# Attention in turns: one ring of six PSUM banks, four scores and then a quad of maxima

## The chip, the cores and the metric

The kernel runs on all 8 cores of one Trainium2 chip in one launch. Each core takes one image of the batch of four (two cores share an image: both compute its attention layer, and each the second layer for half of the pixels). The cores don't exchange data. The metric is the device time of the slowest core in microseconds. TensorE, VectorE, ScalarE, GpSimd and SyncE (SP) are the engines of a core; PSUM has 8 banks, each holding 128 x 512 fp32 values.

## The reference

Layer 0 is area attention on a group-normed image of 256 channels and 64 x 64 pixels, with a 7 x 7 depthwise convolution of the values; layer 1 is a deformable 3 x 3 convolution. Cut to what matters here:

```python
qkv = _bn(_conv(x, qkv_w), ...)                 # 1x1 convolution
# 4 areas of 1024 pixels, 8 heads of 32 channels
attn = jnp.einsum('bhdn,bhdm->bhnm', q, k) * scale
attn = jax.nn.softmax(attn, axis=-1)
out = jnp.einsum('bhdm,bhnm->bhdn', v, attn)
pe = _bn(_conv(v_img, pe_w, pad=3, groups=C), ...)
y = out + pe
x = x + _bn(_conv(y, proj_w), ...)
x = x + deformable_conv(_gn(x), ...)            # layer 1
```

## The kernel before

The attention part is one block in which every engine runs a program of its own, written out by hand; semaphores join them. The work is cut into 8 **units**: 4 areas times 2 groups of 4 heads. A unit has 16 **steps** (2 halves `c` of the 1024 queries, 8 key tiles `t` each). A step is four score matmuls (one per head, 98 rows, fp16, `scores`), four exponentials on ScalarE into `probs` (`pr`, a ring of `RP` = 6 steps), and P.V (`weigh`, four fp32 matmuls in column tiles into the bank `acc`). The scores carry the row maximum as two extra rows (`max_rows` writes them into `q_stack`), so the maxima of a unit have to be known before its first score. They come from 64 cheaper score matmuls per unit (`max_pair`: 32 rows, a row tile per head), each reduced on VectorE (`max_chunk`, 512 elements), run ahead of the unit that uses them.

The order on TensorE is set by **slots**, 32 a unit, two a step: score, a pair of maxima of a later unit, score, and then what the slot's number names: a Q/K projection tile of the unit two ahead (`QK_SLOT`, six matmuls), P.V of the step before (odd slots), the denominators (`DEN_SLOT`), a quad of the 7 x 7 convolution (`CONV_AT`: 5, 7, 7, 7, 7, 7, 14 and 10 quads in the eight units, `conv_quad`). Scores use a ring of two PSUM banks (`ering`), maxima one of three (`mring`); `wbank` serves Q/K tiles, denominators and the transpose of the maxima; `pconv` gathers four quads of the convolution before ScalarE copies it out.

GpSimd adds up `probs` of four steps at a time into `psum` (`add`, 2048 elements each, 12 a unit), and TensorE sums two such totals per half over the partitions (`denominators`). VectorE turns the result, takes the reciprocal, turns it back and multiplies the P.V sum with it (`divide`, parts 0 to 3; part 3 is line 802, `yo * dnm`, both in SBUF). SP issues all the transfers of this block in an order of slots too: rows of the maxima, stacks of Q and K, the convolution's weights (`load_toe`, 1 MB a quad into one of two buffers), results.

## Time and profile before

| | us |
|---|---|
| runs: median of 3 (lowest, highest) | 1045.63 (1043.67, 1100.76) |
| span of the profiled execution, slowest core (7) | 1041.8 |
| spans of the cores | 1009.5 to 1041.8 |
| attention units, core 7 | 98.9 to 661.6 |
| projection and second layer, core 7 | 661.6 to 1041.8 |

A span runs from a core's first instruction to its last; the time of a run also holds what lies around it. The time of the profiled execution itself isn't listed apart from its span; the median of the runs is 3.8 us above that span and the lowest 1.9. Core 7's mean granted TensorE clock is 0.906, the other cores' 0.914 to 0.938.

### The profile page before, as it was taken

What the parts mean: (1) busy time and instruction counts of PE and PEld (TensorE: products, weight loads), DVE (VectorE), ACT (ScalarE), POOL (GpSimd) and SP (SyncE); (2) the same over time, 40 slices, a digit from 0 to 9 for tenths busy, and PEclk for the clock granted to TensorE, in tenths of its full rate; (3) what the DMA queues carried; (4) which work ended last, traced back from release to release, by engine and by line L of the source; (5) the groups of instructions that cost most, each with busy time, mean ns of one, the idle gap of its engine ahead of it and who ended that gap; (6) DMA issues with size and microseconds to landing.
All of it is one profiled execution on the core that took longest, in us unless ns stands there. A gap on an engine that the chain in (4) does not pass through costs nothing. (4 is left out here: it accounts for less than half of the span.)

```text
span 1041.8 us, 15087 instructions; the slowest of 8 cores (1009.5 to 1041.8 us)
## 1 busy us (share of the span) xinstructions
PE 842.8 (81%) x5660; PEld 337.6 (32%) x5660; DVE 649.7 (62%) x1207; ACT 534.5 (51%) x876; POOL 689.8 (66%) x285
## 2 busy tenths in 40 slices
PE   1598999999998999999989798786507687767677
PEld 0254223233232332332334333233303343333333
DVE  4687677777676777677776510255235677677674
ACT  1343466577565765665767668632212343334342
POOL 1550588799789797996998979550054676575650
PEclk9797799999899999998999999998857888898888
DMA  6344315448167265471587569744999899999990
GB/s 207 121 110 136 119 42 143 111 172 247 51 205 217 98 198 172 162 196 59 189 267 247 186 224 315 250 146 94 249 308 325 278 290 321 314 288 299 337 326 24
DMA packets 68641, 209.49 MB, mean 201 GB/s; under 512 B 9292, under 2 KB 27084, under 8 KB 58712
## 3 DMA queue, kind: packets, MB, share of 16 engines
q1 hardware_dynamic: 47256, 132.08, 41.2%
q0 software_dynamic: 20736, 75.51, 22.0%
q10 hardware_dynamic: 576, 0.94, 0.3%
q8 instruction: 45, 0.74, 0.3%
q14 instruction: 28, 0.23, 0.1%
HBM read 178.07 MB, written 30.30 MB: 200 GB/s over the span
## 5 line engine op out<-in xcount | busy, mean ns | idle before, releaser
L717 ACT ACTIVATE probs<-ering 128x512 f32<-128x512 f32 x512 | 345.3, 759 | 185.2 <-PE ering L948 176.1
L756 DVE TENSOR_REDUCE nmx<-mring 128x1 f32<-128x512 f32 x496 | 318.0, 685 | 144.5 <-PE mring L927 143.1
L602 POOL TENSOR_TENSOR psum<-psum,probs 128x2048 f32<-128x2048 f32 x62 | 317.8, 5126 | 14.6 <-POOL psum L602 7.2
L1319 POOL DMA_INDIRECT arena<-gather_table,idc x144 | 154.7, 1074 | 139.8 <-DVE sm L1402 59.0
L602 POOL TENSOR_TENSOR psum<-probs 128x2048 f32<-128x2048 f32 x31 | 160.1, 5164 | 95.9 <-ACT probs L717 95.8
L948 PE MATMUL ering<-q_stack,k_stack 98*128 98x512 f16 x512 | 199.9, 401 | 12.1 <-issue 5.5
L1436 PE MATMUL pac<-smt,wds 128*128 128x512 f32 x288 | 155.0, 689 | 30.0 <-ACT smt L1334 28.9
L962 PE MATMUL acc<-probs,v_odd_pairs 128*32 128x512 f32 x896 | 125.2, 632 | 0.0
L1334 ACT COPY smt<-ptr 128x512 f32<-128x512 f32 x72 | 41.9, 582 | 155.9 <-PE ptr L1448 74.1
L927 PE MATMUL mring<-qk_high 32*128 32x512 f16 x496 | 102.7, 398 | 21.3 <-DVE nmx L756 20.0
L1388 DVE SCALAR_TENSOR_TENSOR arena<-arena,wtc 128x256 f32<-128x256 f32 x144 | 63.6, 480 | 85.4 <-ACT arena L1344 68.9
L948 PEld LDWEIGHTS ering<-q_stack,k_stack 98*128 98x128 f16 x512 | 47.4, 97 | 213.1 <-ACT probs L717 112.2
L1448 PE MATMUL ptr<-cst,sm 128*128 128x128 f32 x288 | 46.5, 292 | 68.2 <-issue 37.4
L999 PE MATMUL pconv<-toep,v_odd_pairs 128*32 128x128 f32 x2048 | 88.3, 310 | 9.5 <-DMA toep<-toe 9.2
L1436 PEld LDWEIGHTS pac<-smt,wds 128*128 128x128 f32 x288 | 60.9, 223 | 100.6 <-issue 68.0
L999 PEld LDWEIGHTS pconv<-toep,v_odd_pairs 128*32 128x32 f32 x2048 | 73.9, 221 | 29.4 <-issue 15.8
L1344 ACT ACTIVATE arena<-arena,wtc 128x256 f32<-128x256 f32 x144 | 65.6, 504 | 30.9 <-DMA arena<-gather_table,idc 25.8
L1448 PEld LDWEIGHTS ptr<-cst,sm 128*128 128x128 f32 x288 | 35.2, 148 | 94.0 <-issue 52.7
L1402 DVE SCALAR_TENSOR_TENSOR sm<-arena,wtc,pb 128x256 f32<-128x256 f32 x144 | 63.2, 479 | 1.8 <-remote 1.1
L1394 DVE SCALAR_TENSOR_TENSOR pb<-arena,wtc 128x256 f32<-128x256 f32 x144 | 63.0, 479 | 2.0 <-remote 2.0
L790 DVE STREAM_TRANSPOSE dnm<-wbank 128x512 f32<-128x512 f32 x16 | 11.3, 708 | 69.8 <-PE wbank L985 69.8
L927 PEld LDWEIGHTS mring<-qk_high 32*128 32x128 f16 x496 | 24.1, 91 | 88.1 <-DVE nmx L756 58.2
(182 smaller groups left out, 634.3 us busy)
## 6 DMA issues: line engine op xcount, KB each, us to landing
toep<-toe SPq DMA_DIRECT2D x64, 1024.0 KB, 6.5
gather_table<-pix SPq DMA_DIRECT2D x16, 512.0 KB, 9.1
q_stack<-queries_keys SPq DMA_DIRECT2D x24, 256.0 KB, 7.0
k_stack<-queries_keys SPq DMA_DIRECT2D x24, 256.0 KB, 8.9
queries_keys<-qk_high SPq DMA_DIRECT2D x8, 512.0 KB, 2.7
queries_keys<-qk_low SPq DMA_DIRECT2D x8, 512.0 KB, 3.8
conv_of_values<-conv_out SPq DMA_DIRECT2D x16, 256.0 KB, 6.5
probs<-xa SPq DMA_DIRECT2D x4, 960.0 KB, 13.0
```

Source lines behind the costliest of these rows:

```text
L602: gp.tensor_tensor(total, part[0] if x == 1 else total, part[x], ALU.add).then_inc(s_add, 1)
L717: act.activation(pr[:, (m * STEPS + step) % RP, n % HQ, :], ering[EBANK[n]][:, :], ACT.Exp, scale=1.0 / WS ** 2).then_inc(s_e, 1)
L756: dve.tensor_reduce(nmx[:, g, h * NT + t, c:c + 1], max_bank(m, n)[0][:, :], AX.X, ALU.max, negate=True).then_inc(s_mf, 1)
L927: mm = pe.matmul(max_bank(m, u)[0][:, :], qkh[rows, g, 0, t * P:(t + 1) * P], qkh[rows, g, 1, c * 512:(c + 1) * 512], start=True, stop=Tru ...
L948: pe.matmul(ering[EBANK[n]][:, :], ks[:, g, h, t * P:(t + 1) * P], qs[:, g, h, c * 512:(c + 1) * 512], start=True, stop=True).then_inc(s_s, 1)
L962: mm = pe.matmul(acc[HD * h:HD * h + HD, :], v[:, at:at + HD], pr[:, (m * STEPS + step) % RP, h, :], start=t == 0, stop=t == NT - 1, tile_ ...
L999: mm = pe.matmul(pconv[PAIRS * j:PAIRS * j + PAIRS, (n % 4) * P:(n % 4 + 1) * P], vodd[:, s:s + PAIRS, QUAD * n + j], tb[n % TR][:, j, s, ...
L1319: gp.indirect_dma_start(gat[:, r, :, :].rearrange("p q c -> p (q c)"), None, tab, bass.IndirectOffsetOnAxis(ap=idc[:, e, u:u + 1], axis=0) ...
L1344: act.activation(pa[:, n % NP, :], gat[:, u % RING, 0, :], ACT.Copy, scale=wtc[:, e, u, 0:1]).then_inc(s_p0, 1)
L1388: dve.scalar_tensor_tensor(pb1[:, n % NP, :], gat[:, u % RING, 1, :], wtc[:, e, u, 1:2], pa[:, n % NP, :], ALU.mult, ALU.add).then_inc(s_c, 1)
L1436: mm = pe.matmul(pac[e][o][:, :], wds[:, k, tap, o * P:(o + 1) * P], smt[:, tap % 3, k, :], start=tap == 0 and k == 0, stop=tap == TAPS - ...
L1448: mm = pe.transpose(ptr[n % 3][:, s, k, :], sm[:, (2 * n + s) % NP, k * P:(k + 1) * P], ident)
```

## The change

The slots become **turns**, 16 a unit, one per step. In a turn TensorE issues the four scores, then (at turn 13) the transpose of the next unit's maxima, then a quad of maxima (two pairs, one wait for all four banks), then P.V of the turn before, then the denominators (turns 10 and 2), a Q/K tile (turns 4, 6, 8, 9) and a convolution quad (8 a unit, 10 in unit 6, 6 in unit 7). In unit 0 three turns have two quads of maxima.

Scores and maxima share one ring of six banks in the order in which they are issued; `RING_OWNER` lists who held each place, and `ring_free` waits for the owner six places back. VectorE reduces a pair of banks with one instruction (1024 elements). `misc` takes the place of `wbank` and of `pconv`, and each of its users waits for the one before it; ScalarE copies each convolution quad out by itself (128 columns). The sums of `probs` go by groups of 3, 3 and 2 steps (`SUM_OF`): 10 adds a unit instead of 12, and three totals per half instead of two, in four buffers. `probs` has 5 steps instead of 6. In the last unit VectorE makes the adds (9 of them).

```diff
-EB, MB = 2, 3
-RP = 6
-SUM = 4
+RING_BANKS = 6
+RP = 5
+SUM_BUFS = 4
+SUM_OF = (3, 3, 2)
...
+CONV_AT = ((1, 3, 5, 7, 11, 12, 14, 15),) * 6 + ((0, 1, 4, 5, 7, 8, 11, 12, 14, 15), (1, 3, 4, 6, 7, 9))
+QK_AT = (4, 6, 8, 9)
+DEN_AT = (10, 2)
+MAX_T = 13
...
+            for m in range(NM):
+                for k in range(TURNS):
+                    for h in range(HQ):
+                        S_BANK[m, k * HQ + h] = len(RING_OWNER)
+                        RING_OWNER.append(("exp", m * EXN + k * HQ + h + 1))
+                    for u, quad in max_quads(m, k):
+                        for n in (2 * quad, 2 * quad + 1):
+                            M_BANK[u, n] = len(RING_OWNER)
+                            RING_OWNER += [("max", u * PAIRS_M + n + 1)] * 2
...
+                    def ring_free(banks):
+
+                        exps = [n for kind, n in (RING_OWNER[b - RING_BANKS] for b in banks if b >= RING_BANKS)
+                                if kind == "exp"]
+                        maxes = [n for kind, n in (RING_OWNER[b - RING_BANKS] for b in banks if b >= RING_BANKS)
+                                 if kind == "max"]
+                        if exps:
+                            pe.wait_ge(s_e, max(exps))
+                        if maxes:
+                            pe.wait_ge(s_mf, max(maxes))
...
+                    def max_scores(m, pairs):
...
+                        ring_free([M_BANK[m, n] + x for n in pairs for x in range(2)])
...
-                        for slot in range(SLOTS):
-                            scores(m, slot * 2)
-                            for unit, n in ahead(slot, m)[::2]:
-                                max_pair(unit, n)
-                            scores(m, slot * 2 + 1)
...
+                        for k in range(TURNS):
+                            for h in range(HQ):
+                                scores(m, k * HQ + h)
+                            if k == MAX_T and m + 1 < NM:
                                 max_transpose(m + 1)
+                            for unit, quad in max_quads(m, k):
+                                max_scores(unit, [2 * quad, 2 * quad + 1])
+                            if k:
+                                weigh(m, k - 1)
+                            elif m:
+                                weigh(m - 1, STEPS - 1)
+                            if den_at(m, k):
+                                denominators(*den_at(m, k))
+                            if qk_at(m, k) is not None:
+                                qk_tile(m + HG, qk_at(m, k))
+                            if quad_at(m, k) is not None:
+                                conv_quad(quad_at(m, k))
```

VectorE's turn, with `first` = 3 for the multiply, two turns after the denominators:

```diff
+                            for u, n in pairs[:1]:
+                                max_pair(u, n)
+                            if k == MAX_T and m + 1 < NM:
+                                max_parts(m + 1)
+                            for d, first in parts:
+                                divide(*d, first)
+                            for u, n in pairs[1:]:
+                                max_pair(u, n)
```

TensorE near the start of a unit, before: slot 2 is a score (L948), a pair of maxima (L927), a score and a convolution quad (L999), and slot 3 the same with P.V (L962) at its end.

```order
L948 MATMUL ering0<-q_stack,k_stack 128x512 [waits s_exp]
L927 MATMUL mring0<-qk_high 128x512 [waits s_max_taken]
L927 MATMUL mring1<-qk_high 128x512
L948 MATMUL ering1<-q_stack,k_stack 128x512 [waits s_exp]
L999 MATMUL pconv<-toep1,v_odd_pairs 32x128 [waits s_toep1]
L999 MATMUL pconv<-toep1,v_odd_pairs 32x128 x15
L948 MATMUL ering0<-q_stack,k_stack 128x512 [waits s_exp]
L927 MATMUL mring2<-qk_high 128x512 [waits s_max_taken]
L927 MATMUL mring0<-qk_high 128x512
L948 MATMUL ering1<-q_stack,k_stack 128x512 [waits s_exp]
L962 MATMUL acc<-probs,v_odd_pairs 32x512 [waits s_v_evac,s_acc_copied,s_exp]
L962 MATMUL acc<-probs,v_odd_pairs 32x512 x3
```

Now, turn 1 of a unit: scores (L1034), maxima (L1012), P.V (L1048), convolution (L1079). Semaphore s_exp is raised by each exponential, s_max_taken by each reduction of maxima.

```order
L1034 MATMUL ring<-q_stack,k_stack 128x512 [waits s_exp] x2
L1034 MATMUL ring<-q_stack,k_stack 128x512 [waits s_max_taken] x2
L1012 MATMUL ring<-qk_high 128x512 [waits s_max_taken,s_exp]
L1012 MATMUL ring<-qk_high 128x512 x3
L1048 MATMUL acc<-probs,v_odd_pairs 32x512 [waits s_v_evac,s_acc_copied,s_exp]
L1048 MATMUL acc<-probs,v_odd_pairs 32x512 x3
L1079 MATMUL misc<-toep0,v_odd_pairs 32x128 [waits s_conv_evac,s_toep0]
L1079 MATMUL misc<-toep0,v_odd_pairs 32x128 x15
```

The maxima moved behind all four scores, as one group with one wait at its head, and P.V and the convolution stand behind that group.

VectorE at the first denominators of unit 0, before (L790, L793, L797 and L802 are the four parts of `divide`):

```order
L790 STREAM_TRANSPOSE dnm<-wbank 128x512 [waits s_den]
L756 TENSOR_REDUCE nmx<-mring1 128x1 [waits s_max_scores]
L793 RECIPROCAL rec<-dnm 128x16 [waits s_den_turned]
L756 TENSOR_REDUCE nmx<-mring2 128x1 [waits s_max_scores]
L797 STREAM_TRANSPOSE dnm<-rec 128x512 [waits s_recip]
L756 TENSOR_REDUCE nmx<-mring0 128x1 [waits s_max_scores]
L802 TENSOR_TENSOR yo<-yo,dnm 128x512 [waits s_acc_copied,s_recip_done]
L756 TENSOR_REDUCE nmx<-mring1 128x1 [waits s_max_scores]
L756 TENSOR_REDUCE nmx<-mring2 128x1 [waits s_max_scores]
```

Now, turns 10 to 13 of unit 0 (L838, L841, L845 and L850 are the four parts, L809 the last reduction of a unit's maxima):

```order
L838 STREAM_TRANSPOSE dnm<-misc 128x512 [waits s_den]
L803 TENSOR_REDUCE nmx<-ring 128x2 [waits s_max_scores]
L841 RECIPROCAL rec<-dnm 128x16 [waits s_den_turned]
L803 TENSOR_REDUCE nmx<-ring 128x2 [waits s_max_scores]
L845 STREAM_TRANSPOSE dnm<-rec 128x512 [waits s_recip]
L809 TENSOR_REDUCE nm<-nmx 128x32 [waits s_max_taken]
L803 TENSOR_REDUCE nmx<-ring 128x2 [waits s_max_scores]
L850 TENSOR_TENSOR yo<-yo,dnm 128x512 [waits s_acc_copied,s_recip_done]
L803 TENSOR_REDUCE nmx<-ring 128x2 [waits s_max_scores] x2
```

The multiply stands between the two pair reductions of turn 12 (of turn 4 for the other half), and each reduction behind it now frees two banks.

## Rows read from the trace of the kernel before

**Rows 1.** The page: span, then busy time and instructions of each engine.

```profile
span 1041.8 us, 15087 instructions; the slowest of 8 cores (1009.5 to 1041.8 us)
...
PE 842.8 (81%) x5660; PEld 337.6 (32%) x5660; DVE 649.7 (62%) x1207; ACT 534.5 (51%) x876; POOL 689.8 (66%) x285
```

**Rows 2.** Stretches of core 7: units 0, 1, 6 and 7.

```profile
core 7: us, PE busy (x) PEld busy (x) DVE busy (x) ACT busy (x) POOL busy (x), PEclk, DMA share, GB/s
98.90:174.70 75.80, 69.32 (x459) 21.79 (x460) 52.76 (x86) 43.30 (x71) 49.49 (x11) 0.87 0.26 82
174.70:243.90 69.20, 66.18 (x538) 22.80 (x538) 51.16 (x79) 47.23 (x72) 60.86 (x13) 0.98 0.54 155
526.00:603.20 77.20, 68.56 (x727) 27.87 (x723) 45.30 (x62) 49.88 (x70) 70.33 (x14) 0.96 0.73 235
603.20:661.60 58.40, 51.51 (x540) 19.08 (x536) 7.15 (x8) 45.52 (x68) 53.21 (x10) 0.99 0.76 245
```

**Rows 3.** Timeline of TensorE, unit 2: start, busy, engine, line, operation, count.

```profile
247.94 1.35 PE L999 MATMUL pconv<-toep,v_odd_pairs 128*32 128x128 f32 x32
249.22 0.39 PE L948 MATMUL ering<-q_stack,k_stack 98*128 98x512 f16 x1
249.55 0.39 PE L927 MATMUL mring<-qk_high 32*128 32x512 f16 x2
249.87 0.39 PE L948 MATMUL ering<-q_stack,k_stack 98*128 98x512 f16 x1
250.19 1.06 PE L962 MATMUL acc<-probs,v_odd_pairs 128*32 128x512 f32 x8
251.19 0.39 PE L948 MATMUL ering<-q_stack,k_stack 98*128 98x512 f16 x1
...
252.15 1.92 PE L985 MATMUL wbank<-psum,ones 128*32 128x512 f32 x16
254.00 0.39 PE L948 MATMUL ering<-q_stack,k_stack 98*128 98x512 f16 x1
```

**Rows 4.** Timeline of several engines, unit 2, around a Q/K tile.

```profile
279.61 0.68 ACT L655 ACTIVATE qk_high<-wbank,bsh 128x512 f16<-128x512 f32 x1
...
280.65 0.39 PE L948 MATMUL ering<-q_stack,k_stack 98*128 98x512 f16 x1
...
280.98 0.39 PE L927 MATMUL mring<-qk_high 32*128 32x512 f16 x2
281.16 1.16 ACT L717 ACTIVATE probs<-ering 128x512 f32<-128x512 f32 x2 [0.38 <-PE ering L948]
...
281.41 1.29 DVE L756 TENSOR_REDUCE nmx<-mring 128x1 f32<-128x512 f32 x2
...
281.52 1.46 PE L893 MATMUL wbank<-x_parts,wqk_parts 128*128 128x512 f16 x6
```

**Rows 5.** Timeline, unit 2: exponentials, and the second score's weight load behind them.

```profile
244.35 1.68 ACT L717 ACTIVATE probs<-ering 128x512 f32<-128x512 f32 x3 [0.81 <-PE ering L948]
...
245.00 0.10 PEld L948 LDWEIGHTS ering<-q_stack,k_stack 98*128 98x128 f16 x1 [0.42 <-ACT probs L717]
```

**Rows 6.** Timeline, unit 3: an add on GpSimd, the multiply, a pair of maxima.

```profile
327.97 5.48 POOL L602 TENSOR_TENSOR psum<-psum,probs 128x2048 f32<-128x2048 f32 x1 [0.24 <-ACT probs L717]
...
331.13 2.88 DVE L802 TENSOR_TENSOR yo<-yo,dnm 128x512 f32<-128x512 f32 x1
...
334.67 0.60 PE L927 MATMUL mring<-qk_high 32*128 32x512 f16 x2 [2.05 <-DVE nmx L756]
```

**Rows 7.** Timeline, unit 6: an add on GpSimd and the multiply.

```profile
583.82 5.50 POOL L602 TENSOR_TENSOR psum<-psum,probs 128x2048 f32<-128x2048 f32 x1 [0.17 <-POOL psum L602]
...
585.46 5.38 DVE L802 TENSOR_TENSOR yo<-yo,dnm 128x512 f32<-128x512 f32 x1
```

**Rows 8.** Line 802, all of core 7: duration ns min/median/max, first and last start.

```profile
L802 DVE TENSOR_TENSOR yo<-yo,dnm x16: 662/1894/5382, 165.3 to 669.9; 128x512 f32<-128x512 f32 x16
```

**Rows 9.** The page: busy us, mean ns | idle before, of the 62 adds.

```profile
L602 POOL TENSOR_TENSOR psum<-psum,probs 128x2048 f32<-128x2048 f32 x62 | 317.8, 5126 | 14.6 <-POOL psum L602 7.2
```

More of the change, by code:

```diff
@@ L416, in store_qk @@
+            MISC.append(("den", NM - 1, 1))
             def store_qk(eng, m):
@@ L450, in build @@
             assert 3 * size <= (NT * (AREA - 1) + 1) * C
-            pbank = ering + mring + [wbank, acc, pconv]
+            pbank = [ring[:, n, :] for n in range(RING_BANKS)] + [acc, misc]
             s_pe4, s_ya4, s_x4 = ([sem(f"s_{x}{a}") for a in range(AREA)] for x in ("conv_in", "att_in", "res_in"))
@@ new lines, in add @@
+                    def add(c, y):
+                        g, x = GROUP_OF[y]
+                        m, first = NM - 1, c * NT + y - x
+                        q = (m * CH + c) * DENS + g
+                        total = psum[:, q % SUM_BUFS, :, :].rearrange("p h n -> p (h n)")
+                        part = [pr[:, (m * STEPS + first + z) % RP, :, :].rearrange("p h n -> p (h n)")
+                                for z in range(x + 1)]
+                        dve.wait_ge(s_e, m * EXN + (c * NT + y + 1) * HQ)
+                        if x == 1:
+                            dve.wait_ge(s_den, q - SUM_BUFS + 1)
+                        else:
+                            dve.wait_ge(s_addv, c * ADDS + ADD_OF[y] - 1)
+                        dve.tensor_tensor(total, part[0] if x == 1 else total, part[x], ALU.add).then_inc(s_addv, 1)
@@ new lines, in _ @@
+                    for m in range(NM):
+                        for k in range(TURNS):
+                            pairs = [(u, n) for u, quad in max_quads(m, k) for n in (2 * quad, 2 * quad + 1)]
+                            parts = [(den_at(*divmod(m * TURNS + k - 1 - late, TURNS)), 1 + 2 * late)
+                                     for late in range(2) if m * TURNS + k - 1 - late >= 0]
+                            parts = [(d, first) for d, first in parts if d]
+                            for u, n in pairs[:1]:
[6 more added lines that the diff above has]
+                                max_pair(u, n)
+                            for d, first in parts:
+                                if first == 1:
+                                    divide(*d, 2)
+                            if k == EARLY - 1 and m + 1 < NM:
+                                max_all(m + 1)
+                            if m == NM - 1:
+                                c, y = divmod(k, NT)
+                                last = c == CH - 1 and GROUP_OF[y][0] == DENS - 1
+                                if GROUP_OF[y][1] and not last:
+                                    add(c, y)
+                            if den_at(m, k):
+                                divide(*den_at(m, k), 0)
+                            if qk_at(m, k) is not None:
+                                qk_low(m + HG, qk_at(m, k))
```

427 lines of the change are left out of this document (207 added, 220 removed).

## The prediction

> **What bounds the kernel now.** I read the page first: TensorE is busy for 842.8 of 1041.8 us on the slowest core, more than any other engine [rows 1]. Busy shares hide stages, so next comes the table of stretches, cut at the first score matmul of each attention unit [rows 2]. The eight units take 562.7 us, from 98.9 to 661.6; the change touches nothing of weight outside them. Unit 0 takes 75.8 us, units 1 to 5 together 351.3 (174.7 to 526.0, about 70 each), unit 6 77.2 and unit 7 58.4. In unit 1 TensorE is busy 66.2 of 69.2 us, so a steady unit is bound by what TensorE issues; unit 7 has no maxima left to prepare, and there TensorE stops at 51.5 of 58.4.
>
> The timeline of TensorE gives the price of each piece of a unit [rows 3]. Score, pair of maxima, score start 0.32 us apart each (249.22, 249.55, 249.87, 250.19), P.V of one step takes 1.00, one quad of the convolution 1.28, the denominators 1.85 (252.15 to 254.00) for two sums. Of the 0.32 only 0.21 is streaming: the six Q/K matmuls, which follow each other without a change of row tile, start every (1.46 - 0.39) / 5 = 0.21 us [rows 4]. The 0.11 is paid where a 98-row score meets a 32-row maximum. A step of four scores, two pairs and P.V is thus 2 x 0.97 + 1.00 = 2.94 us. In all that TensorE seldom waits for the exponentials, because a pair of maxima lies between two scores.
>
> **The turn after, piece by piece.** Four scores in a row cost 0.11 + 4 x 0.21 = 0.97, the four maxima 0.32 if four row tiles run together as two do now, P.V 1.00: 2.29 us of work instead of 2.94. That saving, 0.65 a turn, is what an instruction count promises.
>
> But the ring has six banks and a turn of scores and maxima takes eight. The quad's banks were held by the second pair of maxima of the turn before and by the first two scores of this turn; `max_scores` waits for all of them before its first matmul. So TensorE must see the second exponential of the same turn done. From rows: score starts, exponential starts 0.51 later (280.65, 281.16), the next one 0.56 after it (1.16 - 0.60) [rows 4], each takes 0.60, and TensorE's next weight load starts 0.05 after the end of one (244.35 + 0.60 = 244.95, 245.00) [rows 5]. The quad can start at 0.51 + 0.56 + 0.60 + 0.05 = 1.72 us, while the scores were issued by 0.97. P.V, the denominators, Q/K and the convolution are queued behind that waiting quad. **A bare turn is 1.72 + 0.32 + 1.00 = 3.04 us**, no shorter than 2.94. The expected 0.65 becomes a stall of 0.75.
>
> One steady unit (16 turns): 16 x 3.04 = 48.6; 8 convolution quads x 1.28 = 10.2 (one more than before); 4 Q/K tiles x 6 x 0.21 = 5.2, and 4 x 0.4 = 1.6 because the high-part copy (0.68 [rows 4]) now stands ahead of the first exponential of the next turn, in the chain just worked out; denominators 2 x (1.85 + 0.86) = 5.4, for a third sum of eight instructions; about 0.4 for the transpose. The convolution is now copied out of PSUM after each quad, one 128-column copy ahead of the next turn's exponentials. The quad ends 0.07 into that turn (247.94 + 1.35 against 249.22 [rows 3]) and ScalarE can start 0.12 later (281.04, 281.16), so a copy under 0.32 hides before the first exponential at 0.51. If it cost as much as the 512-column copy's 0.68, it would add 0.36 x 8 = 2.9 a unit; at a quarter of the columns I take nothing. Together 71.4.
>
> **The divide.** The last step of `divide` multiplies two SBUF tiles on VectorE. Its 16 cases take 0.66 to 5.38 us [rows 8] for the same shape. The rows beside it say why: it starts at 331.13 and ends at 334.01, and GpSimd's running add ends at 333.45; during it a pair of maxima on TensorE waits 2.05 us for VectorE [rows 6]. The 5.38 case started 1.6 us into an add and also ended only after it [rows 7]. So it waits for the add in flight.
>
> The Trainium skill, "SBUF — State Buffer", section "Who interferes with whom", says the same: a VectorE instruction with two SBUF inputs and a GpSimd one that reads SBUF exclude each other, and whoever issues second is blocked for the whole instruction. By that rule a multiply issued second costs the rest of the add, and one issued first 0.66, which are the two ends taken below; read as a mere slowing, today's median of 1.89 would be the price [rows 8], and the sum would lie near rival (1).
>
> Where does the multiply fall now? In turns 4 and 12, between the two pair reductions. In these same turns GpSimd has an add that waits for the turn's fourth exponential: done at 0.51 + 3 x 0.56 + 0.60 = 2.79, add 0.2 later, at 3.0 (0.24 in [rows 6]). VectorE gets the quad at 1.72 + 0.43 (280.98, 281.41 [rows 4]), reduces 1024 elements in about 1.22 (two single ones take 1.29), and is at the multiply at 3.37. GpSimd is first by 0.4 us, each time. An add takes 5.13 on average [rows 9]; with the lag of 0.56 seen above the multiply ends at 8.7, and the second pair reduction at 9.85. The next turn's quad waits for that: without it, it would start at 3.04 + 1.28 + 1.72 = 6.04 after turn 12 and, with Q/K and its copy, 6.45 after turn 4. Stalls: 3.9 + 3.4 = 7.3 a unit. If VectorE were first, the multiply would take 0.66 and the stall left would be about 1.2.
>
> The clock: today's 2.05 us stall is where the 32-row pair takes 0.60 instead of 0.39, at 1.2 GHz [rows 3, 6], and a steady unit's granted clock is 0.98 [rows 2]. With two longer stalls a unit I add 1.5. **Steady unit: 71.4 + 7.3 + 1.5 = 80.2 us; five are 401, against 351.3: +50.**
>
> **Unit 0.** 48.6 + 10.2 + 6.8 + 2.7 + 0.4, one divide 3.9, and three turns with two quads, where the second waits for the first's reduction (1.72 + 0.43 + 1.22 + 0.05 = 3.42, P.V at 3.74 instead of 2.04): 5.1. The clock is granted at 0.87 there [rows 2], some 10 us lost; while TensorE waits for exponentials part of that is hidden: 7. Sum 84.7: +9.
>
> **Unit 6.** 12 turns x 3.04, 7 quads of the convolution x 1.28, 5.4, one divide that matters 3.9; the last four turns have no maxima and three convolution quads, about 12.5: 67.3. It had 14 quads and now has 10: -10. **Unit 7** lost its eleven GpSimd adds to nine on VectorE, which has 7.15 us of work there [rows 2], at most 4 x 0.66 = 2.6 each [rows 8], with GpSimd idle. What remains is ScalarE, 45.5 busy [rows 2], plus gaps at the two denominators: 48. -10. The last denominators have four sums instead of five: -1. SP's queue: the rows of the maxima are sent after turn 13's reductions, about 8 us before the next unit's first score, and hide under turns 14 and 15 with their convolution quads; a convolution weight tile has at least three turns from its issue to its use. Both are taken at nothing.
>
> Sum: +50 + 9 - 10 - 10 - 1 = +38, so a span of 1080. The median of the runs, 1045.6, is 3.8 above this span: **1084 us**. A kernel's change is measurable here from about 2%, 21 us.
>
> **Rivals.** (1) VectorE issues the multiply first, or the add is elsewhere: the stalls fall from 7.3 to 1.2 and with them the clock's 1.5; 5 x 7.6 = 38 less, plus 3 in units 0 and 6: 1043. For it: a margin of only 0.4 us, and most cases today cost under 3 us [rows 8]. Against: both engines start from the same exponentials, so the order repeats. (2) Faster: the exponentials' chain is not exposed, and a turn takes nearer its 2.29 us of work. It decides at the point where the second exponential is released within 0.97 us of the first score; the rows say 1.72. Price 111 turns with a quad x 0.75 = 83: 1001. It could come only partly, if the ring waits sat elsewhere than I read them. (3) The four row tiles don't run together but two by two, 0.64 a quad: 111 x 0.32 = +36, 1120. The trace shows two together, starting as one [rows 3], never four. The Trainium skill, "TensorE: Matmul & The Clock Gate", section "Why this matters for your kernels", gives 3.07 times for four 32-row tiles; by that page my estimate is 0.06 to 0.1 more a quad, 7 to 11 us in all. (4) TensorE's clock. If a wait in each turn brought it down to 1.2 GHz for a quarter of the units, at some 1.4 us a turn (scores and P.V streaming 0.86 us longer each, less the hidden stall), that is 0.25 x 128 x 1.4 = 45: 1129. In unit 7, where TensorE idles 12% of the time, the granted clock is 0.99 [rows 2], which speaks against. The Trainium skill has that mechanism, same page, "A second HAM failure mode: psum-queue depth-cycling": short idles from cycling PSUM banks let the clock oscillate.
>
> **Chances.** Forecast 0.58, (1) 0.18, (2) 0.10, (3) 0.08, (4) 0.06. Taking in (1) and the upper part of the forecast but leaving (2), and most of (3) and (4) out: 1036 to 1114. Faster by over 2% (below 1025) is (2) and a tail: 0.11. Within 2% (to 1066.5) is (1) and the low end of the forecast, if the multiply is caught only in one of the two turns: 0.24. Slower: 0.65.
>
> **What would show it.** In a bare turn's timeline: four scores 0.21 apart, then an idle of 0.75 that ends on the exponentials, a quad of 0.32, P.V of 1.00. The multiply at 4 to 5.5 us in nearly all of units 0 to 6 and about 0.7 in unit 7, with GpSimd's add running; the quad of turns 5 and 13 waiting for VectorE over 3 us. Unit 7 near 48. I am wrong if the quad starts before 1.7 us, if the multiply stays under 1 us, or if steady units come below 75.

## The result, and the profile after

| | before | changed kernel |
|---|---|---|
| median of the runs, us | 1045.63 (1036.54 to 1100.76, 5 runs) | 1071.91 (1065.20 to 1107.66, 5 runs) |
| profiled execution, own time / span, us | not listed / 1041.8 | 1065.2 / 1063.4 |
| ratio to before, 95% interval | | 1.0252 (1.0181 to 1.0323) |

Some executions run longer while cores of one die show a lower granted clock; medians and ranges here are of all executions and ratios only of those without it, so a ratio is not the quotient of two medians, and where too few such executions are left none is given.

The change makes the kernel 2.5% slower, with an interval from 1.8 to 3.2%. The forecast was 1084 with a range of 1036 to 1114: the direction holds, and the time lies 12 us under it.

The page of the changed kernel, with the lines that answer to [rows 1, 9], and some groups of part 5 (busy us, mean ns | idle before, and what ended most of it):

```profile
span 1063.4 us, 15229 instructions; the slowest of 8 cores (1042.4 to 1063.4 us)
...
PE 788.3 (74%) x5772; PEld 338.4 (32%) x5772; DVE 679.0 (64%) x960; ACT 478.4 (45%) x924; POOL 572.5 (54%) x262
...
L1012 PE MATMUL ring<-qk_high 32*128 32x512 f16 x512 | 60.5, 414 | 118.7 <-DVE nmx L803 57.9
...
L850 DVE TENSOR_TENSOR yo<-yo,dnm 128x512 f32<-128x512 f32 x16 | 65.0, 4060 | 0.1
```

TensorE is busy for 54.5 us less than before, and the span is 21.6 us longer. The work did shrink, and waits took its place. The largest of them stand at one group: 118.7 us of TensorE's idle time come just before the maxima (L1012), and 57.9 of these, the largest share, end on VectorE's reduction (L803). The last line has the other half of the story: sixteen multiplies of an operation that can take 0.66 us [rows 8] have a mean of 4.06.

The stretches of core 7, cut as in [rows 2]: unit 0, units 1 to 5, unit 6, unit 7, the rest, and one stretch inside unit 4.

```profile
core 7: us, PE busy (x) PEld busy (x) DVE busy (x) ACT busy (x) POOL busy (x), PEclk, DMA share, GB/s
96.70:177.40 80.70, 60.72 (x565) 23.64 (x565) 54.58 (x49) 39.55 (x77) 45.07 (x10) 0.89 0.31 111
177.40:568.10 390.70, 304.71 (x2926) 118.73 (x2925) 269.79 (x236) 195.74 (x390) 250.38 (x51) 0.92 0.52 161
568.10:638.70 70.60, 54.55 (x615) 22.98 (x611) 39.31 (x36) 40.89 (x77) 54.03 (x11) 0.94 0.67 197
638.70:684.50 45.80, 44.69 (x424) 16.30 (x424) 27.35 (x17) 37.09 (x69) 3.08 (x1) 0.94 0.66 195
684.50:1063.40 378.90, 264.29 (x904) 128.21 (x902) 220.40 (x526) 135.12 (x260) 185.21 (x164) 0.81 0.84 264
432.20:441.30 9.10, 5.29 (x51) 2.35 (x50) 7.83 (x5) 2.64 (x5) 8.37 (x2) 0.71 0.26 88
```

Against before: units 1 to 5 take 390.7 instead of 351.3 us (+39.4), unit 0 +4.9, unit 6 -6.6, unit 7 -12.6, the rest -1.3 and the stretch ahead of the units -2.2. The sum is the +21.6 of the span. The granted clock of units 1 to 5 fell to 0.92; in the stretch around one stall, the last row, it is 0.71. The same five units before, at 0.97:

```profile
174.70:526.00 351.30, 333.94 (x2685) 113.80 (x2685) 255.99 (x395) 232.97 (x359) 304.50 (x61) 0.97 0.54 162
```

Two turns of TensorE in unit 4. First a bare one, from one group of scores (L1034) to the next, which answers to [rows 3]:

```profile
411.43 1.04 PE L1034 MATMUL ring<-q_stack,k_stack 98*128 98x512 f16 x4
413.08 0.40 PE L1012 MATMUL ring<-qk_high 32*128 32x512 f16 x4 [0.61 <-ACT probs L769]
413.41 1.07 PE L1048 MATMUL acc<-probs,v_edge 128*32 128x512 f32 x8
414.41 1.04 PE L1034 MATMUL ring<-q_stack,k_stack 98*128 98x512 f16 x4
```

The scores take 0.97 to issue, and then TensorE stands for 0.61 us until an exponential (L769) is done. The quad starts 1.65 us into the turn, the four row tiles are through in 0.33 (413.08 to 413.41), and the turn takes 2.98 us.

Then turns 3 to 5 of unit 4, from an answer for all engines:

```profile
426.05 1.06 PE L1048 MATMUL acc<-probs,v_odd_pairs 128*32 128x512 f32 x8
...
426.93 1.19 PE L1079 MATMUL misc<-toep,v_odd_pairs 128*32 128x128 f32 x32
...
428.05 1.04 PE L1034 MATMUL ring<-q_stack,k_stack 98*128 98x512 f16 x4
...
428.20 0.27 ACT L737 COPY conv_out<-misc 128x128 f32<-128x128 f32 x1 [1.46 <-PE misc L1079]
...
428.56 2.07 ACT L769 ACTIVATE probs<-ring 128x512 f32<-128x512 f32 x4
...
430.13 1.23 DVE L803 TENSOR_REDUCE nmx<-ring 128x2 f32<-128x1024 f32 x1 [0.90 <-PE ring L1012]
430.83 4.51 POOL L643 TENSOR_TENSOR psum<-probs 128x2048 f32<-128x2048 f32 x1 [2.43 <-ACT probs L769]
...
431.27 4.61 DVE L850 TENSOR_TENSOR yo<-yo,dnm 128x512 f32<-128x512 f32 x1
...
435.81 1.21 DVE L803 TENSOR_REDUCE nmx<-ring 128x2 f32<-128x1024 f32 x1
...
437.17 0.61 PE L1012 MATMUL ring<-qk_high 32*128 32x512 f16 x4 [3.81 <-DVE nmx L803]
```

P.V and the convolution together take 2.00 us (426.05 to 428.05), not the 1.00 + 1.28 of [rows 3]. The 128-column copy of 0.27 us is over before the first exponential of the turn could start. Then comes the collision: GpSimd's add starts at 430.83, VectorE's multiply 0.44 later, and the multiply ends at 435.88, 0.54 after the add (430.83 + 4.51 = 435.34). The second pair reduction stands behind it, and TensorE's next quad behind that, after a wait of 3.81 us. It then runs 0.61 instead of 0.40, the slower clock again, as in [rows 6].

The sixteen multiplies (duration ns min/median/max):

```profile
L850 DVE TENSOR_TENSOR yo<-yo,dnm x16: 691/4620/5527, 160.0 to 692.8; 128x512 f32<-128x512 f32 x16
```

The median was 1.89 us before [rows 8] and is 4.62 now. On each of the eight cores the twelve multiplies that meet an add, one in unit 0, ten in units 1 to 5 and one in unit 6, take 4.61 to 5.53. TensorE's waits by what ended them, units 1 to 5 (us in total, times, longest):

```profile
PE ring L1012 <- DVE nmx L803: 43.1, 10, 4.9
PE ring L1012 <- ACT probs L769: 39.4, 57, 0.9
```

Two long waits for the reduction in each unit make 43.1 us, 4.3 each; 57 short ones for the exponentials make 39.4, 0.69 each.

### The profile page after: what moved, and what is told of

The parts are those of the page before. It is cut to its first block and busy times, and to the rows that moved or that the text cites. A ratio compares the mean times of both kernels' runs of the same rounds, so it can differ in the third digit from the quotient of the medians.

```text
span 1063.4 us, 15229 instructions; the slowest of 8 cores (1042.4 to 1063.4 us)
## 1 busy us (share of the span) xinstructions
PE 788.3 (74%) x5772; PEld 338.4 (32%) x5772; DVE 679.0 (64%) x960; ACT 478.4 (45%) x924; POOL 572.5 (54%) x262
## 5 line engine op out<-in xcount | busy, mean ns | idle before, releaser
L803 DVE TENSOR_REDUCE nmx<-ring 128x2 f32<-128x1024 f32 x256 | 304.7, 1227 | 141.9 <-PE ring L1012 140.7
L643 POOL TENSOR_TENSOR psum<-probs 128x2048 f32<-128x2048 f32 x42 | 213.2, 5076 | 211.7 <-ACT probs L769 211.7
L769 ACT ACTIVATE probs<-ring 128x512 f32<-128x512 f32 x512 | 275.3, 633 | 105.9 <-PE ring L1034 60.4
L1034 PE MATMUL ring<-q_stack,k_stack 98*128 98x512 f16 x512 | 143.7, 406 | 6.5 <-issue 4.7
L1012 PE MATMUL ring<-qk_high 32*128 32x512 f16 x512 | 60.5, 414 | 118.7 <-DVE nmx L803 57.9
L643 POOL TENSOR_TENSOR psum<-psum,probs 128x2048 f32<-128x2048 f32 x28 | 139.4, 4979 | 5.1 <-POOL psum L643 5.1
L1048 PE MATMUL acc<-probs,v_odd_pairs 128*32 128x512 f32 x896 | 131.8, 663 | 0.2 <-ACT yo L720 0.2
L1079 PEld LDWEIGHTS misc<-toep,v_odd_pairs 128*32 128x32 f32 x2048 | 81.6, 211 | 41.4 <-issue 36.8
L1079 PE MATMUL misc<-toep,v_odd_pairs 128*32 128x128 f32 x2048 | 84.2, 304 | 0.9 <-DMA toep<-toe 0.9
L1034 PEld LDWEIGHTS ring<-q_stack,k_stack 98*128 98x128 f16 x512 | 42.9, 101 | 97.3 <-issue 43.2
L1012 PEld LDWEIGHTS ring<-qk_high 32*128 32x128 f16 x512 | 15.2, 92 | 180.6 <-ACT probs L769 108.8
L850 DVE TENSOR_TENSOR yo<-yo,dnm 128x512 f32<-128x512 f32 x16 | 65.0, 4060 | 0.1
## 6 DMA issues: line engine op xcount, KB each, us to landing
k_stack<-queries_keys SPq DMA_DIRECT2D x24, 256.0 KB, 10.1
```

Of the source, the lines that this page charges most:

```text
L643: gp.tensor_tensor(total, part[0] if x == 1 else total, part[x], ALU.add).then_inc(s_add, 1)
L769: act.activation(pr[:, (m * STEPS + k) % RP, h, :], ring[:, S_BANK[m, n] % RING_BANKS, :], ACT.Exp, scale=1.0 / WS ** 2).then_inc(s_e, 1)
L803: dve.tensor_reduce(nmx[:, g, :, c].rearrange("p (h t) -> p h t", t=NT)[:, h:h + 2, t], ring[:, b:b + 2, :], AX.X, ALU.max, negate=True).t ...
L1034: pe.matmul(ring[:, S_BANK[m, n] % RING_BANKS, :], ks[:, g, h, t * P:(t + 1) * P], qs[:, g, h, c * 512:(c + 1) * 512], start=True, stop=Tr ...
L1048: mm = pe.matmul(acc[HD * h:HD * h + HD, :], v[:, at:at + HD], pr[:, (m * STEPS + step) % RP, h, :], start=t == 0, stop=t == NT - 1, tile_ ...
L1079: mm = pe.matmul(misc[PAIRS * j:PAIRS * j + PAIRS, 0:P], vodd[:, s:s + PAIRS, QUAD * n + j], tb[n % TR][:, j, s, :], start=s == 0, stop=s ...
```

## The experiments

All ratios are to the kernel before, run on the same chip. The unit lengths are those of the slowest core of each profiled execution, from the first score of a unit to the first of the next; unit 7 ends with the start of its last score.

| kernel | median us | ratio, 95% interval | unit 0 | units 1 to 5 | unit 6 | unit 7 |
|---|---|---|---|---|---|---|
| changed kernel | 1071.91 | 1.0252 (1.0181 to 1.0323) | 80.7 | 77.5 to 78.4 | 70.6 | 45.8 |
| multiply a turn earlier | 1000.18 | 0.9621 (0.9492 to 0.9750) | 76.0 | 67.9 to 68.2 | 64.8 | 46.1 |
| that add a step later | 1002.80 | 0.9632 (0.9534 to 0.9730) | 75.5 | 67.9 to 68.0 | 62.1 | 45.1 |
| P.V ahead of the quad | 987.55 | 0.9457 (0.9367 to 0.9547) | 71.8 | 63.7 to 65.5 | 67.7 | 45.8 |
| both | 969.56 | 0.9256 (0.9138 to 0.9374) | 67.9 | 60.6 to 64.7 | 64.2 | 43.8 |
| quad in two pairs, each with its wait | 1008.60 | none given | 69.9 | 67.3 to 67.8 | 64.0 | 44.6 |
| adds in two halves | 1036.70 | none given | 78.0 | 71.2 to 75.4 | 71.0 | 45.1 |
| both, loads moved, unit 6's maxima rows earlier | 965.29 | 0.9266 (0.9178 to 0.9354) | 67.9 | 60.7 to 60.8 | 68.9 | 44.4 |
| both, loads moved, unit 6's quads moved | 967.52 | 0.9300 (0.9196 to 0.9403) | 67.9 | 60.7 | 65.5 | 42.6 |

The kernel before had a median of 1045.0 beside the first four experiments, 1037.3 beside the two pairs, the half adds and the first of the last two, and 1055.7 beside the last.

### The multiply a turn earlier

Does the collision make the kernel slow? All parts of the divide come one turn after the denominators, the multiply behind both reductions of that turn, instead of between the reductions of the next.

```diff
-                                     for late in range(2) if m * TURNS + k - 1 - late >= 0]
+                                     for late in range(1) if m * TURNS + k - 1 - late >= 0]
...
                                     divide(*d, 2)
+                                    divide(*d, 3)
```

> The changed kernel, but VectorE makes the multiply right behind the turn back of the reciprocals, in turns 3 and 11, when GpSimd's last add is over and the next one has not begun. Theory (the multiply waits for the add in flight, and the next quad of maxima for the reduction behind it): the multiply takes about 0.7 us in units 1 to 5 instead of 4.6 and 5.4, TensorE's idle that ends on a reduction falls from 43 us in five units to under 8, a steady unit from 78.3 to about 71, and the time by 35 to 45 us, to 0.975 to 0.99 of the kernel before. Rival (VectorE has too much to do in these turns, whatever the order): the multiply is as long or what stands behind it waits as long, and the time moves by less than 10 us.

Three views of it: the multiplies; units 1 to 5; and TensorE's waits on compute in them.

```profile
L850 DVE TENSOR_TENSOR yo<-yo,dnm x16: 691/693/1627, 159.6 to 632.7; 128x512 f32<-128x512 f32 x16
```

```profile
173.50:513.50 340.00, 282.76 (x2928) 114.05 (x2925) 227.85 (x236) 195.73 (x390) 253.53 (x51) 1.00 0.61 184
```

```profile
PE ring L1013 <- ACT probs L769: 53.7, 75, 1.1
```

The waits for the reduction are gone, a unit takes 68.0 instead of 78.1 us, and the kernel is 3.8% faster than before. Nearly all of it lies in the two turns behind the multiplies: in unit 3, 10.1 of 10.4 us, as turn 5 went from 8.97 to 4.31 and turn 13 from 8.42 to 2.97. The gain is larger than expected: the slowest span is 63.7 us shorter than the changed kernel's, where 35 to 45 stood, and a unit came to 68.0 instead of 71; 50.7 us of it lie in units 1 to 5, 4.7 in unit 0 and 5.8 in unit 6. The rival is out. The waits for the exponentials stayed (53.7 us in 75 quads, 0.72 each). The granted clock of the five units is 1.00, with such a wait in nearly every turn. Thus in these runs the stalls of 4.3 us lower the clock, and those of 0.72 do not.

### The add a step later

The same question from the other side: the multiply stays, and the one GpSimd add that meets it waits for one more step of exponentials.

```diff
-                        gp.wait_ge(s_e, m * EXN + (y + x + 1) * HQ)
+                        gp.wait_ge(s_e, m * EXN + (y + x + (2 if (y + x) % NT == 4 else 1)) * HQ)
```

> The changed kernel with VectorE's order untouched: only GpSimd's adds of steps 4 and 12 wait for the exponentials of one step more, so that they start a turn later, behind the multiply. Theory: the multiply takes about 0.7 us at its old place and the gain is nearly that of the early multiply, 30 to 45 us; a part of it may come back if the adds run late and ScalarE waits for a free step of probs. Rival (the place of the multiply between two reductions costs the time, not the add beside it): no change beyond 10 us.

```profile
L850 DVE TENSOR_TENSOR yo<-yo,dnm x16: 681/896/1811, 160.3 to 627.9; 128x512 f32<-128x512 f32 x16
```

The multiply, at its old place, takes 0.7 to 1.2 us in the steady units, and these are as long as in the first experiment (turn 5 of unit 3 4.31, turn 13 2.97). So it is not the multiply's place on VectorE that costs, but GpSimd's add beside it, and a multiply of 0.7 to 1.2 us between the two reductions delays TensorE by nothing. The slowest span is 66.3 us shorter than the changed kernel's, where 30 to 45 stood; the loss feared from late adds does not show.

### P.V ahead of the quad

Is the wait for the exponentials the price of a bare turn? Here P.V of the turn before is issued between the scores and the quad.

```diff
-                            for unit, quad in max_quads(m, k):
-                                max_scores(unit, [2 * quad, 2 * quad + 1])
                             if k:
                                 weigh(m, k - 1)
                             elif m:
                                 weigh(m - 1, STEPS - 1)
+                            for unit, quad in max_quads(m, k):
+                                max_scores(unit, [2 * quad, 2 * quad + 1])
```

> The changed kernel with P.V ahead of the quad of maxima on TensorE, the multiply where it was. Theory (the quad waits for the turn's second exponential, 1.65 us into the turn): scores and P.V fill 1.97 us, the wait is gone, a turn without other stalls takes about 0.65 less; some 14 turns a unit gain it, 9 us a unit in units 0 to 6, 50 to 60 us in all, to 0.97 of the kernel before; the 4.3 us waits for the multiply stay. It may stop at VectorE, whose two reductions take 2.4 us a turn. Rival (the quad waits for the reductions of the turn before, not for the exponentials): it gains under 10 us, as the reductions only start later.

TensorE in a bare turn of unit 3:

```profile
300.81 1.04 PE L1034 MATMUL ring<-q_stack,k_stack 98*128 98x512 f16 x4
301.77 1.06 PE L1048 MATMUL acc<-probs,v_edge 128*32 128x512 f32 x8
302.77 0.39 PE L1012 MATMUL ring<-qk_high 32*128 32x512 f16 x4
303.10 0.73 PE L1034 MATMUL ring<-q_stack,k_stack 98*128 98x512 f16 x2
```

No wait is left: 2.29 us for the turn, which is the prediction's sum of the pure work, 0.97 + 0.32 + 1.00. The rival, a wait for the reductions of the turn before, is out. A turn with a convolution quad takes 3.60 instead of 4.02. The saving against the changed kernel, 13 us in a unit and 76.1 in the slowest span where 50 to 60 were expected, has a second part that I had not aimed at: in unit 1, turn 12's multiply now starts at 224.96, GpSimd's add at 225.19, and the multiply takes 0.68. Turn 13 is 2.40 instead of 8.42. Turn 4's still takes 4.30 us in units 1 to 5; the longest of all, in unit 0, takes 4.75.

### Both together

The edits of the first and the third experiment in one kernel:

```diff
-... for late in range(2) if m * TURNS + k - 1 - late >= 0]
+... for late in range(1) if m * TURNS + k - 1 - late >= 0]
...
+                                    divide(*d, 3)
...
-                            for unit, quad in max_quads(m, k):
-                                max_scores(unit, [2 * quad, 2 * quad + 1])
...
+                            for unit, quad in max_quads(m, k):
+                                max_scores(unit, [2 * quad, 2 * quad + 1])
```

> The changed kernel with both edits: the multiply early and P.V ahead of the quad. If the two stalls are separate, the gains add: 80 to 100 us less than the changed kernel, a steady unit of 61 to 64 us, 0.93 to 0.95 of the kernel before. If VectorE is the next bound (32 reductions of 1.2, Q/K low parts, divides, 50 us a unit) or GpSimd (10 adds of 5.1), the sum falls short, to 60 to 75 us.

A unit without a further delay takes 60.7 us: 7.3 less than with the early multiply alone, so this is what P.V's place is worth by itself. The savings of the two edits in the slowest span, 63.7 and 76.1 us, do not add (95.7), since P.V's place had already freed the multiplies of turn 12. The 95.7 lie within the 80 to 100 expected, though not for the reason given there: each edit alone gave more than expected, and the sum of the two was not reached. Units 2 and 4 are 4 us longer than 1, 3 and 5. In their turn 4 TensorE shows a wait of which the kernels with the quad ahead of P.V show 0.2 us at most, and P.V ahead alone 1.9:

```profile
246.50 2.56 PE L980 MATMUL misc<-x_parts,wqk_parts 128*128 128x512 f16 x6 [2.25 <-DMA x_parts<-x_parts_later]
```

The first Q/K tile waits 2.25 us for its input, then runs at half the clock (2.56 for six, 1.46 in [rows 4]). In unit 4 it waits 2.06 us and still runs 1.47, and the four scores and P.V behind it take 1.86 and 1.87. One long multiply is left as well: in turn 4 of unit 6 GpSimd's add starts at 495.20 and the multiply 0.11 later, at 495.31; it takes 5.80 us, and turn 5 of that unit 8.91. All eight cores show it, with 5.79 to 5.93.

### The quad in two pairs

In place of one wait for all four banks, each pair of maxima waits for its own two.

```diff
-                                max_scores(unit, [2 * quad, 2 * quad + 1])
+                                max_scores(unit, [2 * quad])
+                                max_scores(unit, [2 * quad + 1])
```

> The changed kernel with the quad's one wait split: the first pair of maxima waits only for its own two banks (the second pair of the turn before), the second pair for the turn's first two exponentials. Theory (TensorE's idle ahead of the quad ends on the second exponential, which the second pair needs anyway): P.V starts no earlier, only VectorE gets its first pair 0.7 us sooner; its multiply is then issued before GpSimd's add in turns 4 and 12 and escapes the add, so that the collision goes though nothing but a wait was split: a gain of 40 to 70 us, near the early multiply. Rival (the quad's common wait is itself the cost of a turn): a bare turn falls from 2.97 to about 2.3 us.

The bare turn stays at 2.96 us: the second pair still needs the second exponential of the turn. Yet a unit is 67.3 to 67.8 us. The first pair now runs right behind the scores, and its reduction starts 1.40 us into turn 4 (185.61 to 187.01) where it was 2.08 (428.05 to 430.13). GpSimd's add still starts 2.77 us into the turn. That turns the order of the two engines (core 1, the slowest of this run, unit 1):

```profile
185.61 1.04 PE L1034 MATMUL ring<-q_stack,k_stack 98*128 98x512 f16 x4
...
187.01 1.23 DVE L803 TENSOR_REDUCE nmx<-ring 128x2 f32<-128x1024 f32 x1 [0.94 <-PE ring L1012]
...
188.15 0.68 DVE L850 TENSOR_TENSOR yo<-yo,dnm 128x512 f32<-128x512 f32 x1
188.38 5.72 POOL L643 TENSOR_TENSOR psum<-probs 128x2048 f32<-128x2048 f32 x1 [2.57 <-ACT probs L769]
```

Multiply and add overlap as before, but the multiply came 0.23 us first. It takes 0.68, and the add 5.72. In the changed kernel it came 0.44 second and took 4.61. Who issues first decides, and a margin of some tenths of a microsecond turns 4 us. In turn 12 the multiply is first too, by 0.31 to 0.34, and takes 1.39 to 1.55. The slowest span is 62.2 us shorter than the changed kernel's, within the 40 to 70 expected.

The Trainium skill, "SBUF — State Buffer", section "Who interferes with whom", has this as a rule: one of a VectorE instruction with two SBUF inputs and a GpSimd one that reads SBUF gets the shared ports for its whole length, and the issue order says which. The trace agrees in both orders: 0.68 us when first, 4.61 when second.

### The adds in two halves

If the multiply waits for the add in flight, an add of half the size should cost half.

```diff
-                        gp.tensor_tensor(total, part[0] if x == 1 else total, part[x], ALU.add).then_inc(s_add, 1)
+                        first = part[0] if x == 1 else total
+                        gp.tensor_tensor(total[:, 0:1024], first[:, 0:1024], part[x][:, 0:1024], ALU.add)
+                        gp.tensor_tensor(total[:, 1024:2048], first[:, 1024:2048], part[x][:, 1024:2048], ALU.add
+                                         ).then_inc(s_add, 1)
```

> The changed kernel with each add of GpSimd made in two instructions of 1024 elements; order and waits untouched. Theory (the multiply is blocked until the GpSimd instruction in flight ends, not slowed by GpSimd's activity): it waits for one half, and takes 2 to 3 us instead of 4.6 to 5.4; the quad behind it waits about 2 us less in each of the two turns: 20 to 30 us in all, about half of what the early multiply gives. Rival (the two share a port evenly, so the multiply is slow as long as adds run): the multiply stays over 4 us and the time within 5 us.

```profile
L853 DVE TENSOR_TENSOR yo<-yo,dnm x16: 691/2458/5601, 160.0 to 662.1; 128x512 f32<-128x512 f32 x16
```

The median fell from 4.62 to 2.46. The slowest span is 25.4 us shorter than the changed kernel's, within the 20 to 30 expected, and the median of 1036.7 is close to the 1037.3 of the kernel before. Nine of the twelve multiplies that meet an add take 2.4 to 3.3 us, so GpSimd's activity alone does not hold them up. But it isn't a half each time, and three take 5.5 to 5.6 (core 0, GpSimd and VectorE in one stretch of unit 3):

```profile
377.22 3.16 POOL L644 TENSOR_TENSOR psum<-probs 128x1024 f32<-128x1024 f32 x1 [4.72 <-ACT probs L772]
377.63 5.60 DVE L853 TENSOR_TENSOR yo<-yo,dnm 128x512 f32<-128x512 f32 x1
380.34 2.34 POOL L645 TENSOR_TENSOR psum<-probs 128x1024 f32<-128x1024 f32 x1
```

The multiply ended at 383.23, 0.55 after the second half (382.68). The two halves follow each other without a gap, and the waiting VectorE did not get in between. In another case it did: 2.46 us from 268.29 to 270.75, with the first half from 267.85 to 270.20. What decides between the two is open.

### Loads earlier, and unit 6

The last two start from both edits. The load of the Q/K input is issued six turns earlier, in turn 10 of a unit instead of turn 0 of the next, and in the first of them unit 6 sends the rows of its maxima a turn earlier; in the second one convolution quad of unit 6 moves from turn 4 to turn 3.

```diff
-                            if k == 0 and g == 0 and 1 < i + 1 < NA:
-                                load_parts(i + 1)
+                            if k == 10 and g == HG - 1 and i + 2 < NA:
+                                load_parts(i + 2)
```

```diff
-MAX_T = 13
+MAX_T = (13, 13, 13, 13, 13, 13, 12, 13)
```

> Both edits (early multiply, P.V first), and two of SP's and TensorE's turns moved: the load of the next area's x parts is issued six turns earlier, and the maxima of the last unit are turned in turn 12 of unit 6, not 13. Theory: units 2 and 4 lose the 3.4 us in which their first Q/K tile waits in turn 4, and become as long as units 1, 3 and 5 (60.7); the start of unit 7 has nothing left to wait for. 7 to 12 us less than with both edits, 955 to 963 us, 0.915 to 0.92 of the kernel before. Rival (the wait in turn 4 is for something else, as Q/K's copy out): no change.

The load's part came true: all of units 1 to 5 are at 60.7 to 60.8, and the rival is out. The rest did not: 7 to 12 us were expected, and the slowest span is 6.2 shorter than with both edits. Unit 6 grew from 64.2 to 68.9. The long multiply of its turn 4, already there with both edits, is still there (core 3):

```profile
490.74 5.42 POOL L643 TENSOR_TENSOR psum<-probs 128x2048 f32<-128x2048 f32 x1 [2.86 <-ACT probs L769]
490.86 5.86 DVE L850 TENSOR_TENSOR yo<-yo,dnm 128x512 f32<-128x512 f32 x1
```

Its turn 5 went from 8.91 to 10.86 us. Turn 12, where the transpose of the maxima now stands, took 5.10 instead of 3.01, and turns 0 and 1 together 2.2 more. Why those two grew is open.

The second of them, without the change of the rows:

```diff
-CONV_AT = ((1, 3, 5, 7, 11, 12, 14, 15),) * 6 + ((0, 1, 4, 5, 7, 8, 11, 12, 14, 15), (1, 3, 4, 6, 7, 9))
+CONV_AT = ((1, 3, 5, 7, 11, 12, 14, 15),) * 6 + ((0, 1, 3, 5, 7, 8, 11, 12, 14, 15), (1, 3, 4, 6, 7, 9))
```

> Early multiply, P.V first, x parts loaded earlier; the maxima of the last unit turned in turn 13 again; and in unit 6 one convolution quad moved from turn 4 to turn 3, as in the steady units, so that turn 3 is not the short one and the multiply is issued before GpSimd's add of step 4. Theory: the one long multiply that is left (5.86 us, in turn 4 of unit 6) becomes 0.7 to 1.7, turn 5 of unit 6 falls from 10.9 us to about 4.5, unit 6 from 68.9 to 61 to 63, and the time to 955 to 960 us, 0.92 of the kernel before. Rival (turn 5 of unit 6 waits for a convolution weight tile): it stays over 8 us.

```profile
489.34 0.69 DVE L850 TENSOR_TENSOR yo<-yo,dnm 128x512 f32<-128x512 f32 x1
...
490.49 2.01 PE L1080 MATMUL misc<-toep,v_odd_pairs 128*32 128x128 f32 x32 [4.29 <-DMA toep<-toe]
```

The multiply is back at 0.69 us (core 1) and turn 5 at 4.50, as expected, and the rival is out for that turn. But the moved convolution quad now waits 4.29 us for its weight tile, and turn 3 takes 8.60 instead of 2.29: unit 6 has 65.5 us where 61 to 63 stood, and the median is 967.5 where 955 to 960 stood. One wait took the other's place. This version, the one before it and plain "both" are 7.0 to 7.4% faster than the kernel before, with intervals that overlap: which of them is best these runs don't tell.

## Why the prediction came out as it did

The direction came from two steps, and both were seen: TensorE exposed to the exponentials in each turn, and the multiply behind GpSimd's add.

**The median above the span.** The forecast put the median 3.8 us above the span, as before; it stands 8.5 above. So the time missed by 12 us, and the span, which the steps below add up to, by 16.4 (1041.8 + 38 against 1063.4).

**The bare turn.** Forecast 3.04, with the quad at 1.72; measured 2.98 and 1.65. The wait was 0.61 where 0.75 was forecast. With P.V ahead of the quad it vanishes and the turn falls to 2.29, so the wait is the ring's, as the step says. Rival (2) is out; its condition was that the wait is not exposed.

**Four row tiles.** The quad takes 0.33 us from its start to P.V's, as the forecast had it. Rival (3), two by two at 0.64, is out.

**The multiply.** Forecast 4 to 5.5 us in nearly all of units 0 to 6, 0.7 in unit 7, with GpSimd first by 0.4. Measured 4.61 in turn 4 and 5.4 to 5.5 in turn 12, 0.69 in unit 7, and GpSimd first by 0.39 to 0.49. The stall of the quad behind it: 43.1 us in five units are 8.6 a unit; of these 1.2 (2 x 0.61) would have been there anyway for the exponentials, which leaves 7.4 where the sum has 7.3.

**The clock, priced too low.** Without the collision a unit loses 10.1 us (78.1 to 68.0), and 7.4 of it is the stall. The other 2.7 is slower work behind it; the sum had 1.5. Around turn 12's stall in unit 4 the timeline of TensorE shows how long that lasts:

```profile
478.68 0.62 PE L1012 MATMUL ring<-qk_high 32*128 32x512 f16 x4 [4.76 <-DVE nmx L803]
479.23 1.94 PE L1048 MATMUL acc<-probs,v_odd_pairs 128*32 128x512 f32 x8
481.10 1.89 PE L1034 MATMUL ring<-q_stack,k_stack 98*128 98x512 f16 x4
482.97 0.61 PE L1012 MATMUL ring<-qk_high 32*128 32x512 f16 x4
```

P.V takes 1.94 instead of 1.07, the four scores 1.89 instead of 1.04, and the next quad is still at 0.61: a whole turn at 1.2 GHz after a wait of 4.76 us. The forecast's 1.5 was set beside stalls of some 2 us before, without a sum of its own.

**The turn's work, priced too high.** This is the term that missed most: 71.4 us forecast for a unit without any collision, 68.0 measured, in the first two experiments alike. The parts: the convolution quad adds 1.05 to a turn (4.02 against 2.97), not 1.28, which is 1.8 a unit; the bare part of 16 turns is 0.07 shorter, 1.1; the high-part copy delays the turn behind each of four Q/K tiles by 0.28, not 0.4, 0.5. The 1.28 was read where the quad stood between two 98-row scores; now it follows P.V. That this is what makes it cheaper fits two things: the weight loads shown at the end, and the kernels with P.V ahead of the quad of maxima, where the convolution stands behind the 32-row maxima and costs 1.31 again (3.60 - 2.29). Its place was not changed by itself. Together, 80.2 against 78.1: +3.4 from this term, -1.3 from the clock, a partial cancelling. Over five units this is 10.3 us (401 against 390.7) of the 16.4 by which the span was forecast too long.

**Unit 0, unit 7 and the start.** Unit 0 came to 80.7, 4.0 under its 84.7, with the same cheaper turns. Unit 7 came to 45.8 instead of 48, the stretch ahead of the units 2.2 shorter, which the sum did not have.

**Unit 6, a step that failed.** It came to 70.6 instead of 67.3, since I had taken the send of the rows of the maxima "at nothing". The queue of SP, and TensorE at the start of unit 7:

```profile
622.80 3.33 SPq L538 DMA_DIRECT2D toep<-toe  x2
...
628.78 0.51 SPq L556 DMA_DIRECT2D q_stack<-mhi  x1
629.34 0.64 SPq L556 DMA_DIRECT2D q_stack<-mlo  x1
...
638.67 0.58 PE L1034 MATMUL ring<-q_stack,k_stack 98*128 98x512 f16 x1 [4.74 <-issue]
```

The sends go out at 628.78 and 629.34, behind weight tiles of the convolution, and the first score of unit 7 starts 9.3 us after the second, having waited 4.74. All sixteen sends of these rows, from issue to landing:

```profile
DMA to landing us min/median/max: 1.7/1.8/9.2
```

The 9.2 is this second one: it lands 0.08 us before the score starts. At the usual 1.8 it would have landed before the 633.93 at which TensorE began to wait. Unit 6 has quads in turns 14 and 15, as I said, but no maxima there to fill its turns. Turn 15 of unit 6 takes 7.90 in the changed kernel, 7.40 with the early multiply, 5.43 with the later add and 4.03 with both, and in each of these the score starts 0.08 to 0.09 us after the second send lands. So the failed step is the time that the send takes there, not the turn in which it is issued. Sent a turn earlier, the rows land 4.8 us ahead of the score, which then waits for nothing, and turn 15 takes 3.49, with another wait in turn 12. Ahead of it in the queue stand two weight tiles of 1 MB and two stores, the last of which lands at 638.24; which of them holds the send up was not tested.

**Rival (1)** would have been right in its mechanism and far too high in its time: 1043 forecast for a multiply that goes first, 1000 to 1003 measured. Of the 39.5 us between its span (1043 - 3.8) and the 999.7 of the early multiply, 23 lie in units 1 to 5 (5 x 72.6 against 340.0): besides the work above, it kept a stall of 1.2 us a unit, and the later add shows none. Its condition did not hold: with a forecast margin of 0.4 us GpSimd was first in twelve of thirteen cases in units 0 to 6. The margin was small all the same, for the two pairs turned the order by bringing VectorE's first reduction 0.68 us forward. **Rival (4)**, the clock falling from a wait in each turn, is out: with a wait of 0.72 in each quad and no long ones, the granted clock of five units is 1.00. The Trainium skill, "TensorE: Matmul & The Clock Gate", section "A second HAM failure mode: psum-queue depth-cycling", warns of an oscillation from such short idles; here the measurement decides, and there is none.

## What to carry to other kernels

When a change groups matmuls on one ring of banks, work out for the first matmul of the group which release it needs and put independent work of that length ahead of it, not behind it: the same instructions gave 2.98 or 2.29 us a turn. Before moving a two-input VectorE instruction, look at what GpSimd has in flight at that moment; whichever comes second pays for the rest of the other, and if the margin is under half a microsecond, plan for the bad order or make the good one certain with a wait or another turn. After each stall that goes, read the timeline again: a load and a weight tile became the next waits here, of 2.1 to 4.3 us. And take the time of a small transfer from a place where as much is queued ahead of it: the same send landed in 1.8 us by the median and in 9.2 behind two weight tiles and two stores.

## What the runs showed of the hardware

- A VectorE multiply behind a GpSimd add ended 0.54 us after it (435.88 against 435.34), and 0.55 in both cases of the half adds; beside no add it takes 0.68 or 0.69 at the least. Two GpSimd instructions without a gap can both go ahead of it: 5.60 us over halves of 3.16 and 2.34.
- Not every long multiply has an add beside it: with both edits the multiply of turn 12 takes 1.62 to 1.69 us in units 1 to 5 on all eight cores, and on core 7 it runs from 213.27 to 214.94 while the adds end at 212.49 and start again at 215.09. The cause is open.
- The convolution quad right behind P.V costs 1.05 us (4.02 - 2.97, the turns of unit 3 with and without it) instead of 1.28, both with 32-column tiles: its weight loads begin at 426.50, 0.45 us after P.V's start and ahead of its own first matmul at 426.93:

```profile
426.50 0.22 PEld L1079 LDWEIGHTS misc<-toep,v_odd_pairs 128*32 128x32 f32 x4 [0.30 <-issue]
```

- Four 32-row tiles run in the time of two: 0.33 us for a quad against the 0.32 of a pair [rows 3].
- The granted clock of units 1 to 5 was 0.92 with two waits of 4.3 us on average in each unit, and 1.00 with 75 waits of 0.72 us and none of those. After a single wait of 2.25 us for a load the next six matmuls ran at 1.2 GHz; after one of 2.06 us the next six ran at 2.4 GHz (1.47 us) and the four scores behind them at 1.2 (1.86).
- The same 8 KB send took 1.7 to 9.2 us from issue to landing.
